# Pairwise logits in the halves of TensorE's rows, and ScalarE scaling and copying in the solver's hops

### Which function is being tuned?

```python
q, k, v = heads(qkv)                       # 16 heads of dimension 8; q, k rotated
logits = einsum('bhqd,bhkd->bhqk', q, k) * 8 ** -0.5
probs = softmax(logits + causal_mask, axis=-1)          # 512 x 512 per head
L = eye(s) - tril(probs, -1)
rhs = diagonal(probs)[..., None] * v
A = solve_triangular(L, rhs, lower=True)   # each row needs all rows before it
s = A.reshape(b, s, 128) @ Wd.T + bd
g = silu(L1_ffn(xn))                       # top-2 of 8 experts, capacity 1280
x = x + s * g
```

### What does the change do?

In `attend`, queries lose their zero halves: rows 0 to 50 of each half hold one head, and a matmul contracts only over the 51 (or, on the diagonal block, 52) rows of its half, one matmul for each half, into two different PSUM banks. The row 51 carries a constant BIG against keys outside the block's second half of 64, for queries in the first half; the rest of the mask is added by matmuls of 64 rows by 64 columns. In `solve_block`, ScalarE scales the probabilities of hops 1 to 3 (32 instructions of 128x32 for each hop, in place of two VectorE instructions of 128x512), makes both copies of the turned rows, and TensorE turns the next hop's probabilities ahead of the tiles. `RT` and `own` are laid out otherwise, so that VectorE's 32x32 transposes read `RT` in order.

```diff
@@ attend: exp_logits
                 for J in range(I + 1):
-                    out = big[n % n_big][:, J * 2 * P:(J + 1) * 2 * P]
-                    last = nc.tensor.matmul(out, Kst[b % 2][:, s, J * P:(J + 1) * P], Qexp[b % 2][:, 2 * s:2 * s + 2, :],
-                                            start=True, stop=(J < I), skip_group_check=True)
-                last = nc.tensor.matmul(out, identb[:, :], masks[:, 1:2, :].broadcast_to([P, 2, P]), start=False,
-                                        stop=True, skip_group_check=True)
+                    for hh in range(2):
+                        r = slice(HALF * hh, HALF * hh + (DIAG_ROWS if J == I else EXP_ROWS))
+                        nc.tensor.matmul(big[n % n_big][:, hh * L + J * P:hh * L + (J + 1) * P], Kst[b % 2][r, s, J * P:(J + 1) * P],
+                                         Qexp[b % 2][r, s, :], start=True, stop=(J < I), skip_group_check=True)
+                for a in range(2):
+                    for hh in range(2):
+                        r = slice(HALF * hh, HALF * (hh + 1))
+                        c0 = hh * L + I * P + a * HALF
+                        last = nc.tensor.matmul(big[n % n_big][:, c0:c0 + HALF], spread[r, a, :], masks[r, 1, :], start=False,
+                                                stop=(a == 1), skip_group_check=True)
@@ attend: max_logits, now for a pair of banks
-                nc.tensor.matmul(diagonal, identb[:, :], masks[:, 0:1, :].broadcast_to([P, per_bank, P]), start=True,
-                                 stop=False, skip_group_check=True)
                 for j in range(per_bank):
-                    h = n * per_bank + j
-                    last = nc.tensor.matmul(out[:, j * keys_ahead:(j + 1) * keys_ahead], Qmax[b % 2][:, h, :],
-                                            Kst[b % 2][:, h // 2, 0:keys_ahead], start=False, stop=(j == per_bank - 1),
-                                            skip_group_check=True)
+                    s = w * per_bank + j
+                    for k0, k1 in ((0, keys_now), (keys_now, keys_ahead)):
+                        for hh in range(2 if k1 else 0):
+                            if k0 == 0 and j == 0 and m + hh >= 3:
+                                pe.wait_ge(max_done, m + hh - 2)
+                            r = slice(HALF * hh, HALF * hh + (DIAG_ROWS if k1 == keys_ahead else EXP_ROWS))
+                            nc.tensor.matmul(max_banks[(m + hh) % 3][:, j * keys_ahead + k0:j * keys_ahead + k1], Qmax[b % 2][r, s, :],
+                                             Kst[b % 2][r, s, k0:k1], start=(k0 == 0 and j == 0), stop=False, skip_group_check=True)
+                for a in range(2):
+                    for hh in range(2):
+                        r = slice(HALF * hh, HALF * (hh + 1))
+                        heads = max_banks[(m + hh) % 3][:, 0:per_bank * keys_ahead].rearrange("p (j t) -> p j t", j=per_bank)
+                        last = nc.tensor.matmul(heads[:, :, keys_now + a * HALF:keys_now + (a + 1) * HALF], spread[r, a, :],
+                                                masks[r, 0:1, :].broadcast_to([HALF, per_bank, HALF]), start=False, stop=(a == 1),
+                                                skip_group_check=True)
...
@@ attend: the sums' copy, VectorE
-                    nc.vector.tensor_copy(RT[:, :, LT * b:LT * (b + 1), :].rearrange("p c u q -> p u c q"),
-                                          bank[6][:, :].rearrange("p (u c q) -> p u c q", u=LT, c=NSUB)).then_inc(sum_read, 1)
+                    nc.vector.tensor_copy(RT[:, :, :, LT * b:LT * (b + 1)].rearrange("p c q u -> p (c q) u"),
+                                          bank[6][:, :].rearrange("p (u q) -> p q u", u=LT)).then_inc(sum_read, 1)
@@ solve_block: TensorE
             for c in range(NSUB):
+                if c + 1 < NSUB:
+                    turn_next(c + 1)
                 for k in tiles[c]:
...
-                if c + 1 < NSUB:
-                    turn_next(c + 1)
                 turn_rows(c)
@@ solve_block: ScalarE
+            def scale_probs(c):
+                act.wait_ge(rz_ready, c + 1)
+                for g in range(per_sub * c, per_sub * (c + 1)):
+                    act.wait_ge(probs_turned, g)
+                    for i in range(TURN):
+                        q = g * TURN + i
+                        last = nc.scalar.activation(Pn[:, q, :], bank[g % 2][:, i * SUB:(i + 1) * SUB], ACT.Copy, scale=rZ[:, q:q + 1])
+                    last.then_inc(probs_scaled, 1)
+
             for c in range(NSUB):
+                if c + 1 < NSUB:
+                    scale_probs(c + 1)
                 for k in tiles[c]:
...
-                act.wait_ge(rows_turned, 2 * c + 1)
-                nc.scalar.copy(kept_rows(c, 0, 4), wide[ks, 0:half].rearrange("p (d g t) -> p d g t", d=4, g=4)).then_inc(act_kept, 1)
+                for i in range(2):
+                    act.wait_ge(rows_turned, 2 * c + i + 1)
+                    nc.scalar.copy(kept_rows(c, 4 * i, 4 * i + 4), turned_rows(c, 4 * i)).then_inc(act_kept, 1)
@@ solve_block: VectorE
             def turn_before(c):
-                base(nc.vector.transpose(before[:, :, :], RT[:, c, :, :].rearrange("p t q -> p q t")))
-                base(nc.vector.reciprocal(rZ[:, c * SUB:(c + 1) * SUB], before[:, :, HD]))
+                base(nc.vector.transpose(before[:, :, :], RT[:, c, :, :]))
+                nc.vector.reciprocal(rZ[:, c * SUB:(c + 1) * SUB], before[:, :, HD]).then_inc(rz_ready, 1)
...
-            def keep_rows(c):
-                ks = slice(c * SUB, (c + 1) * SUB)
-                dve.wait_ge(rows_turned, 2 * c + 2)
-                nc.vector.tensor_copy(kept_rows(c, 4, 8), wide[ks, half:2 * half].rearrange("p (d g t) -> p d g t", d=4, g=4)).then_inc(dve_kept, 1)
...
             for c in range(NSUB):
-                scale_probs(c)
-                if c:
-                    keep_rows(c - 1)
+                if c == 0:
+                    scale_first()
                 add_before(c)
...
-            keep_rows(NSUB - 1)
```

More of the change, by code:

```diff
@@ L31 @@
 ROWS = len(K_PARTS) * HD
+HALF = P // 2
+EXP_ROWS = ROWS + 3
+DIAG_ROWS = ROWS + 4
 PAD = P // 2 - ROWS
@@ L937, in solve_attention @@
         Pn = probs[:, :].rearrange("p (q k) -> p q k", k=SUB)
-        Qmax = [sb(f"Qmax{i}", [P, NH, P], BF16) for i in range(2)]
-        Qexp = [sb(f"Qexp{i}", [P, NH, P], BF16) for i in range(2)]
-        Eoff = sb("Eoff", [P, 4, 3, 2, P])
+        Qmax = [sb(f"Qmax{i}", [P, NSLOT, P], BF16) for i in range(2)]
+        Qexp = [sb(f"Qexp{i}", [P, NSLOT, P], BF16) for i in range(2)]
+        Eoff = sb("Eoff", [P, 4, 2, 3 * P])
         RT = sb("RT", [P, NSUB, SUB, SUB])
@@ L948, in solve_attention @@
         later, term = sb("later", [P, HD, SUB]), sb("later_term", [P, HD, SUB])
-        crossed = sb("crossed", [P, SUB // 4, 4 * (SUB + HD)])
-        own = sb("own", [P, 4, SUB, HD])
+        crossed = sb("crossed", [P, SUB // 4, 4 * (SUB + 1)])
+        own = sb("own", [P, 4, SUB // 4, HD * 4])
         mx = sb("mx", [P, 2, BH])
@@ L953, in solve_attention @@
         mxT = sb("mxT", [P, 3, P], BF16)
-        masks = sb("masks", [P, 2, P], BF16)
+        masks = sb("masks", [P, 2, HALF], BF16)
+        spread = sb("spread", [P, 2, P], BF16)
         identb = sb("identb", [P, P], BF16)
         one = sb("one", [P, 32])
-        c_in = sem("solve_c_in")
+        edge = sb("edge", [P, 1])
+        c_in, cleared = sem("solve_c_in"), sem("solve_cleared")
         steps = ExpertSteps(nc, sb, sem, rows_dram, o_dram, w["L1_ffn_c_fc"], w["L1_ffn_c_proj"], ident, bank[2], bank[3:5], bank[5])
@@ L968, in _ @@
                 nc.vector.tensor_copy(identb[:, :], ident[:, :])
-                nc.vector.memset(Qmax[1][:, :, :], 0.0)
-                dve.wait_ge(c_in, 16)
[L971 to L975, removed]
+                for i in range(2):
+                    nc.vector.memset(Qmax[i][:, :, :], 0.0).then_inc(cleared, 1)
+                nc.vector.memset(spread[:, :, :], 0.0).then_inc(cleared, 1)
+                nc.vector.tensor_tensor(edge[:, :], ident[:, DIAG_ROWS - 1:DIAG_ROWS], ident[:, HALF + DIAG_ROWS - 1:HALF + DIAG_ROWS],
+                                        ALU.add).then_inc(cleared, 1)
+                dve.wait_ge(cleared, 4)
+                nc.vector.tensor_scalar(edge[:, :], edge[:, :], BIG, None, ALU.mult).then_inc(cleared, 1)
+                for hh in range(2):
+                    r = slice(HALF * hh, HALF * (hh + 1))
+                    for a in range(2):
+                        nc.vector.tensor_copy(spread[r, a, HALF * a:HALF * (a + 1)], ident[r, HALF * hh:HALF * (hh + 1)])
+                dve.wait_ge(c_in, 16)
+                for hh in range(2):
+                    r = slice(HALF * hh, HALF * (hh + 1))
+                    nc.vector.tensor_copy(masks[r, :, :], RT[r, 0, 0:8, :].rearrange("p (a t) q -> p a (t q)", a=2)[:, :, HALF * hh:HALF * (hh + 1)])
+                dve.wait_ge(cleared, 5)
+                for i in range(2):
```

(102 more changed lines are left out.)

20 lines of the change are left out of this document (5 added, 15 removed).

### What did one profiled run look like?

One profiled execution on the slowest core, in us unless ns is written; L12 is line 12 of the kernel. 1 busy time (PEld: TensorE's weight loads), 2 busy tenths in 40 slices (PEclk: granted clock), 3 DMA queues, 4 the chain that ended last, 5 costly groups with the idle time before them and its releaser, 6 DMA issues. The chain is left out here.

```text
span 1319.9 us, 24117 instructions
## 1 busy us (share of the span) xinstructions
PE 975.0 (74%) x8437; PEld 766.7 (58%) x8458; DVE 875.7 (66%) x2703; ACT 465.2 (35%) x1066; POOL 347.5 (26%) x410
## 2 busy tenths in 40 slices
PE   5377399993247406696888978788997898988854
PEld 5166299992232104465775557675666776767754
DVE  6655273221968806598987879977888983039867
ACT  2233144442423300241224532225552126952125
POOL 1177255552006617002140002230002131002231
PEclk9998599997558857796788987788997678987777
DMA  9399388863403886541203520303431213521118
GB/s 213 54 186 261 98 245 242 232 206 93 117 26 83 248 242 148 127 123 34 70 29 92 131 67 24 102 24 107 121 90 48 68 35 102 152 73 41 29 37 235
DMA packets 241800, 153.60 MB, mean 116 GB/s; under 512 B 80432, under 2 KB 226096, under 8 KB 241424
## 3 DMA queue, kind: packets, MB, share of 16 engines
q1 hardware_dynamic: 232528, 133.04, 39.2%
q0 software_dynamic: 9152, 19.02, 4.4%
HBM read 96.76 MB, written 55.24 MB: 115 GB/s over the span
## 5 line engine op out<-in xcount | busy, mean ns | idle before, releaser
L1186 DVE TENSOR_REDUCE mx<-banks 128x1 f32<-128x384 f32 (+3 forms) x352 | 203.4, 635 | 59.6 <-PE banks L1110 51.4
L1166 ACT ACTIVATE Eoff<-banks 128x256 f32<-128x256 f32 (+2 forms) x192 | 114.9, 599 | 86.8 <-PE banks L1095 77.7
L800 POOL DMA_INDIRECT o_dram<-step_o,step_to x80 | 85.7, 1071 | 212.0 <-ACT step_o L789 199.8
L1168 ACT ACTIVATE Ed<-banks 128x256 f32<-128x256 f32 x256 | 97.9, 382 | 111.3 <-PE banks L1095 111.3
L1106 PE MATMUL banks<-masks,identb 128*128 128x128 bf16 (+2 forms) x352 | 91.1, 259 | 61.2 <-DMA Qmax<-q_stack 50.2
L1093 PE MATMUL banks<-Qexp,Kst_Pn 128*128 128x256 bf16 x640 | 115.4, 282 | 22.5 <-DMA Qmax<-q_stack 11.3
L1402 DVE TENSOR_TENSOR prod<-A,Kst_Pn 128x80 f32<-128x80 f32 (+15 forms) x512 | 129.9, 297 | 0.6
L1409 DVE TENSOR_REDUCE A<-prod 128x8 f32<-128x80 f32 (+15 forms) x512 | 126.9, 291 | 0.0
L1308 POOL TENSOR_TENSOR A<-A,Kst_Pn 128x256 f32<-128x256 f32 x16 | 14.5, 908 | 412.1 <-DVE Kst_Pn L1343 412.1
L1110 PE MATMUL banks<-Kst_Pn,Qmax 128*128 128x128 bf16 (+3 forms) x491 | 117.7, 312 | 0.0
L756 PE MATMUL banks<-step_xT,step_w 128*128 128x256 f32 x320 | 101.6, 473 | 2.1 <-issue 1.5
(11 more groups left out here) (205 smaller groups left out, 1864.0 us busy)
## 6 DMA issues: line engine op xcount, KB each, us to landing
Kst_Pn<-k_stack SPq DMA_DIRECT2D x32, 512.0 KB, 4.4
rows_dram<-blank SPq DMA_DIRECT2D x12, 858.0 KB, 11.5
e_w<-in_L_w1T_dram SPq DMA_DIRECT2D x39, 256.0 KB, 3.0
e_w<-in_L_w2T_dram SPq DMA_DIRECT2D x39, 256.0 KB, 3.6
Qmax<-q_stack SPq DMA_DIRECT2D x64, 96.0 KB
Qexp<-q_stack SPq DMA_DIRECT2D x64, 96.0 KB
Kst_Pn<-k_stack SPq DMA_DIRECT2D x16, 384.0 KB, 4.1
step_xt<-rows_dram SPq DMA_DIRECT2D x40, 132.0 KB, 2.3
```

What stands on the lines that cost most here:

```text
L800: self.nc.gpsimd.indirect_dma_start(self.o_dram, bass.IndirectOffsetOnAxis(self.to[n][:, j:j + 1], 0), self.o[n][:, j, :], None).then_inc( ...
L1166: nc.scalar.activation(Eoff[:, n % 4, 0:I, :, :].rearrange("p j h q -> p (j h q)"), big[n % n_big][:, 0:I * 2 * P], ACT.Exp, scale=scale)
L1168: nc.scalar.activation(Ed[:, :, :].rearrange("p (g t) q -> p g t q", g=4)[:, 2 * (n % 2):2 * (n % 2) + 2, n // 2, :], big[n % n_big][:, I ...
L1186: nc.vector.tensor_reduce(out, logits, AX_X, ALU.max, negate=True).then_inc(max_done, 1)
```

### How fast was the old version?

| | us |
|---|---|
| median of 3 runs (lowest, highest) | 1323.97 (1321.8, 1327.36) |
| profiled execution: time, span | 1321.72, 1319.9 |
| PE, DVE, ACT busy in the span | 975.0, 875.7, 465.2 |
| attend blocks, roughly | 533 to 598, 698 to 788, 892 to 1001, 1098 to 1178 |
| solve blocks, roughly | 598 to 698, 788 to 892, 1001 to 1098, 1178 to 1279 |
| row maxima (L1186): 128x512 and 128x384 inputs, mean of one | 0.682, 0.549 |
| copies of turned rows, 32x512 (L1299 on ACT, L1355 on DVE), one | 1.077, 1.066 |

### What was expected?

It took TensorE to pace the attend blocks, and VectorE (ScalarE in the last) once the halves overlap. From 1324 us, less 24 in attend blocks, plus 12 in solve blocks, it forecast 1312 us, range 1288 to 1338.

### Faster or slower?

Slower: a run takes 1.7% more time than it did.

| | before | after |
|---|---|---|
| median of the runs, us (lowest, highest) | 1322.88 (1321.29, 1327.36) | 1345.13 (1342.08, 1349.33) |
| span of the profiled execution, us | 1319.9 | 1343.6 |
| ratio, 95% interval | | 1.0171 [1.0149, 1.0193] |

What follows compares the result with a forecast made beforehand.

Steps and rivals of the forecast that it cites:

- Halves of TensorE's rows run side by side: Attend blocks: matmuls of the two halves overlap, so the columns of logits and masks cost about half.
- TensorE paces the attend blocks: Attend blocks: TensorE sets the pace before; after, VectorE, or ScalarE in the last block; 24 us gained together.
- Gains of 3, 10 and 4 us: First, third and last attend blocks: forecast savings towards the floors of VectorE or ScalarE, part of 24 us.
- The second block's 7 us: Second attend block: forecast saving of 7 us towards VectorE's floor, part of 24 us.
- The solve part costs 12 us: Four solve blocks: 3 us lost in each, 12 in all, with ScalarE's scalings ahead of the tiles' gelu.
- hops with two tiles come out about even, those with three lose: Solve blocks, by hop: no change with two tiles, a loss with three; 3 us lost per block.
- my 2: Solve hops: ScalarE's scalings hold TensorE some 2 us longer than the turning that moves.
- priced a scaling at 0.21 us: Solve hops: ScalarE's scaled copy of 128x32 estimated at 0.21 us, 7 us for a hop's 32.
- VectorE's transposes: Solve blocks: the 2.09 us transposes should shorten; no size given.
- VectorE's savings mostly turn into waiting: Solve blocks: time VectorE saves on two 0.70 us scalings and a row copy per hop mostly becomes waiting.
- the sum: Whole kernel: 1324 us less 24 in attend blocks plus 12 in solve blocks, giving 1312 us.
- The strongest way to the other side: Attend blocks: halves do not overlap, TensorE about 10 us more, ScalarE's 12 added: 1346 us; slower overall had chance 0.23.

### Why was the prediction wrong?

I forecast 1312 us, 12 us faster; the kernel took 1345.13 us against 1322.88, ratio 1.0171 [1.0149, 1.0193]. **The main cause is TensorE's clock in the second attend block (of the four blocks of 128 queries): with the change it was granted 1.2 GHz from end to end (0.50) where it had run at 0.95, and the block took 113.3 us instead of 88.0.** That is 25.3 us, more than the whole loss. One added, useless matmul of 512 columns for each pair of heads in that block brought the clock to 0.96, the block to 91.9 us and the kernel to 1325.55 us, which is level with the old kernel and no gain over it.

Point by point:

- *Halves of TensorE's rows run side by side.* Right. Groups of 1024 and 768 columns in all, which in a row would need 0.43 and 0.32 us at 2.4 GHz, were followed by the next group after 0.23 and 0.17 us.
- *TensorE paces the attend blocks, so when its columns cost half, VectorE or ScalarE becomes the pace.* This is the step that failed. It took TensorE's time per column as fixed. Running the halves side by side also took away work that had kept the clock up. At 1.2 GHz TensorE still paced the second block: the work for two pairs of heads took 3.12 us against 2.27 before, and in the whole block VectorE waited 32.9 us for TensorE's logits where it had waited 12.5. Where the clock did stay up, the step held: with a burst of matmuls in front of that block, VectorE was busy 1.92 of 2 us and TensorE 1.64, until the clock fell back some 11 us behind the burst; and in the fourth block at full clock ScalarE was busy 10.0 of 10 us (1170 to 1180).
- *Gains of 3, 10 and 4 us in the first, third and last attend blocks.* They came as 4.1, 0.1 and 6.1. The second block's 7 us became a loss of 25.3. The third block's granted clock fell from 0.96 to 0.88, with one stretch of 10 us at 0.56. At full clock VectorE was busy 35.5 of 40 us there (0.89), and before 76.2 of 90 (0.85). From these two shares I estimate that the third block would have gained some 4 us at full clock, so 10 was too much in any case.
- *The solve part costs 12 us, 3 in each block: hops with two tiles come out about even, those with three lose.* Its size was wrong: alone, on the old attend blocks, it took 1323.41 us against 1322.56, ratio 1.0012 [0.9998, 1.0027]. The loss in the third hop was there: with the solve part alone, from the first pair of rows of the third hop to that of the fourth it took 2.3 to 2.7 us longer in three blocks and 0.4 us less in the other. The first hop lost 1.9 to 2.4 us, the second gained 0.9 to 2.1. TensorE's turning plus ScalarE's 32 scalings put the first gelu of the third hop 8.1 us behind the hop's start instead of 2.2, so 5.9 more for 4.86 us of turning that moved: 1.1 us net instead of my 2. I had priced a scaling at 0.21 us, and it took 0.18.
- *What pays for it.* VectorE's transposes, which I had expected to shorten but had given no price, fell from 2.09 to 1.25 us; two of them stand at each block's start, from which the first pair of rows came 1.7 us sooner. Two things I had left out: copying the turned rows became faster by layout (0.57 us for 1.08), and TensorE's clock. With the turnings no longer in front of them, turning the rows and summing over earlier hops ran at 2.4 GHz in 8 of 12 hops of the solve part alone, where the kernel before had 1.2 GHz in all 12: 1.04 and 1.95 us for 1.94 and 3.64, so 2.6 us of TensorE's work in each such hop. How much of that shortens the hop, and whether the place of the turnings alone does it, is not shown.
- *VectorE's savings mostly turn into waiting.* Right. Its waits for GpSimd's product in the hops grew from 3.1 to 61.2 us in all, 8.0 us in one place.
- *What the sum had no term for.* The new setup lies ahead of the attention, and nothing hides it: in the profiled execution the first logits of the first attend block came 9.0 us later. In the four other traces of kernels with the new attend part they came 4.3 to 7.5 us later, and 0.8 us later with the solve part alone, so 9.0 is the high end. GpSimd's selection for the constant keys (3.8 us) and its addition to the queries (3.1 us) lie in that stretch, and the kernel's early sends start 3.3 us later (63.2 for 59.9). How the delay divides was not tested by a run.
- *The strongest way to the other side.* It gave 1346 us, near the measured time, for a reason that the trace refutes (that the halves would not overlap) and with 12 us from the solve part that are not there. The agreement is chance.

The split of the parts agrees: the attend part alone, on the old solve blocks, had its second block at 0.50 and 113.2 us too, in a run of 1343.77 us.

Open: why the second block's own work cannot hold 2.4 GHz where the first and last attend blocks of the same form do (0.90 and 0.95). After a burst that had raised the clock, it fell back some 11 us later, so a cold start alone does not explain it. The same added columns over half the rows held the clock too (0.95, the block 90.1 us) in a run of 1329.67 us; two other runs of that kernel took 1358 and 1363 us, and no profile shows which block was slow in them. Nor is it known why the attend part alone took 1374 and 1382 us in two of its four runs.

### What carries over to other kernels?

Before you halve TensorE's work, ask which engine will pace the stage then and whether TensorE's clock will stay up: here one block sat at half clock for its whole 113 us and lost 25 us where 7 had been hoped for. The order of the work counts too: in the solver, with the small turnings moved away from the end of a hop, most of the matmuls there ran at full clock. Look at the granted clock stage by stage, before and after; identical matmuls at two durations (eight sums at 0.43 and 0.65 us here) are the quickest gauge. To test a suspicion of the clock, add work that changes nothing else: if the stage gets shorter while the granted clock rises, it is shown.

### What did the runs show of the hardware that was not expected?

- Adding 64 matmuls over 128 rows and 512 columns made a block 21.4 us shorter, at a granted clock of 0.96 in place of 0.50.
- A burst of 20 such matmuls, 6.3 us busy, brought the clock from 0.50 to 1.00, and the block that followed, with TensorE busy 1.64 of 2 us, lost it again some 11 us behind the burst's end.
- In the block held at 0.50 TensorE was busy 100.3 of 113.3 us, more of the time than in stretches of the same form that ran at 1.00 (8.8 of 10 us in the first attend block). The busy share in the profile did not tell which clock the block got.
- In the solver's hops the same 8 and 64 matmuls took 1.94 and 3.64 us behind 32 turnings of 32x32 (granted clock 0.50), and 1.04 and 1.95 us with the turnings moved ahead of the experts' tiles (1.00).
- A 32x32 transpose by VectorE of 128x1024 took 1.25 us from data in order and 2.09 us from data with a stride; a ScalarE copy of 32x512 took 0.57 us and 1.08 us in two layouts.
